# Norms of both output stages: a square root on ScalarE and a reciprocal on VectorE in place of a power on GpSimd

## The edit

The norms of both output stages no longer use GpSimd. ScalarE takes the square root of the variance, with eps as its bias (`deviation`, at the start of its iteration for the sums, at lag 6 for the tokens). VectorE takes the reciprocal of the root where it applies the norm, and no longer adds eps to the variance. GpSimd keeps the add and, in layer 0, the power of the mixture's own scale; the norm of the stage that projects the tokens is not touched.

```diff
--- before.py
+++ after.py
@@ -260,8 +260,10 @@
 
 class Norm:
 
-    def __init__(self, chip, carve, eps, banks, depth=2, zn=None, width=E, by_act=0, by_pool=False):
-        self.by_act, self.by_pool = by_act, by_pool
+    def __init__(self, chip, carve, eps, banks, depth=2, zn=None, width=E, by_act=0, by_pool=False, by_root=False):
+        self.by_act, self.by_pool, self.by_root = by_act, by_pool, by_root
+        if by_root:
+            self.root, self.rooted = carve(depth, G), Flow(chip, "norm_rooted")
         if by_pool:
             self.minus, self.raised = carve(depth, G), Flow(chip, "norm_raised")
         self.chip, self.banks, self.depth = chip, banks, depth
@@ -303,13 +305,18 @@
         dve.sem_inc(self.paced, 1)
         for t in range(G):
             last = dve.bn_aggr(self.mv[:, u, t, :], self.st[:, u % 2, t, :])
-        if self.by_pool:
+        if self.by_pool or self.by_root:
             self.agg.done(last)
             return
         last.then_inc(self.links, 1)
         dve.wait_ge(self.links, n + 1)
         self.agg.done(dve.scalar_tensor_tensor(self.var[:, u, :], self.mv[:, u, :, 1], self.gain,
                                                self.lift.to_broadcast([P, G]), ALU.mult, ALU.add))
+
+    def deviation(self, act, n, u):
+
+        self.agg.ready(act, n)
+        self.rooted.done(act.activation(self.root[:, u, :], self.mv[:, u, :, 1], ACT.Sqrt, bias=self.lift, scale=self.gain))
 
     def rstd(self, pool, n, u):
         if self.by_act:
@@ -326,6 +333,12 @@
             self.shifted.done(pool.tensor_tensor(self.shift[:, u, :], self.minus[:, u, :], self.r[:, u, :], ALU.mult))
 
     def apply(self, dve, src, n, u):
+        if self.by_root:
+            if self.by_act:
+                self.applied_act.free(dve, n)
+                dve.sem_inc(self.paced, 1)
+            self.rooted.ready(dve, n)
+            self.scaled.done(dve.reciprocal(self.r[:, u, :], self.root[:, u, :]))
         self.scaled.ready(dve, n)
         if self.by_act and not self.by_pool:
             self.shifted.done(dve.scalar_tensor_tensor(self.shift[:, u, :], self.mv[:, u, :, 0], -1.0,
@@ -872,7 +885,7 @@
     small = Carve(chip.small)
     before = chip.work[:, 12288:].rearrange("p (s g e) -> p s g e", s=RING, g=G)
     with chip.phase(f"{tag}_combine"):
-        norm = Norm(chip, small, (EPS_LN,), banks=(0, 1), width=C, by_act=3)
+        norm = Norm(chip, small, (EPS_LN,), banks=(0, 1), width=C, by_act=3, by_root=True)
         lin = Linear(chip, small, "w", [par["out"][0]], [(par["out"][1], E)], par["lnc_w"], par["lnc_b"], bank=2, copies=2)
         before_in = [chip.sem(f"before_in{k}") for k in range(RING)]
         w_pair = small(2 * E)
@@ -909,7 +922,6 @@
 
             @block.gpsimd
             def _(pool):
-                norm.open_pool(pool)
                 added.open(pool)
                 follow.open_pool(pool)
 
@@ -918,8 +930,7 @@
                     pool.sem_inc(norm.paced, 1)
                     gated.ready(pool, n)
                     added.done(pool.tensor_tensor(group(n), group(n), before[:, u, :, :], ALU.add))
-                engine_loop(pool, GROUPS, RING, [(lambda n, u: norm.rstd(pool, n, u % 2), 0), (add, 4)]
-                            + follow.gpsimd(pool))
+                engine_loop(pool, GROUPS, RING, [(add, 4)] + follow.gpsimd(pool))
 
             @block.vector
             def _(dve):
@@ -949,7 +960,8 @@
                 def keep(n, u):
                     projected.free(act, n)
                     norm.keep_raised(act, n, u % 2)
-                engine_loop(act, GROUPS, 4, [(lambda n, u: norm.apply_act(act, sums(n), n, u % 2), 0), (keep, 1)]
+                engine_loop(act, GROUPS, 4, [(lambda n, u: norm.deviation(act, n, u % 2), 0),
+                                             (lambda n, u: norm.apply_act(act, sums(n), n, u % 2), 0), (keep, 1)]
                             + follow.scalar(act))
 
             @block.tensor
@@ -981,7 +993,7 @@
 
     def begin(self, carve, complete):
         self.complete = complete
-        self.norm = Norm(self.chip, carve, (EPS_LN,), banks=(2, 3), depth=4, by_act=2)
+        self.norm = Norm(self.chip, carve, (EPS_LN,), banks=(2, 3), depth=4, by_act=2, by_root=True)
 
     def load(self, sp):
         pass
@@ -993,7 +1005,7 @@
         pass
 
     def open_pool(self, pool):
-        self.norm.open_pool(pool)
+        pass
 
     def open_vector(self, dve):
         pass
@@ -1005,7 +1017,7 @@
         self.norm.open_pe(pe)
 
     def gpsimd(self, pool):
-        return [(lambda n, u: self.norm.rstd(pool, n, u % 4), 7)]
+        return []
 
     def vector(self, dve):
         def stats(n, u):
@@ -1017,7 +1029,8 @@
     def scalar(self, act):
         def keep(n, u):
             self.norm.keep(act, n, u, out=self.xt[:, bass.ds(n * G, G), :].rearrange("p g n -> p (g n)"))
-        return [(lambda n, u: self.norm.apply_act(act, self.group(n), n, u), 8), (keep, 10)]
+        return [(lambda n, u: self.norm.deviation(act, n, u), 6),
+                (lambda n, u: self.norm.apply_act(act, self.group(n), n, u), 8), (keep, 10)]
 
     def tensor(self, pe):
         return [(lambda n, u: self.norm.turn(pe, n, u), 9)]
@@ -1036,7 +1049,7 @@
     def begin(self, carve, complete):
         chip, self.complete = self.chip, complete
         carve.at = self.mixture.tables
-        self.norm = Norm(chip, carve, (EPS_LN,), banks=(2, 2), depth=4, by_act=2)
+        self.norm = Norm(chip, carve, (EPS_LN,), banks=(2, 2), depth=4, by_act=2, by_root=True)
         self.logits = chip.banks[:, 3, 0:G * EXPERTS].rearrange("p (g e) -> p g e", g=G)
         self.wr = carve(EXPERTS)
         self.empty = carve(SLOTS * SLOT // P // GROUPS, ROW)
@@ -1100,7 +1112,7 @@
         def score(n, u):
             self.routed.ready(act, n)
             self.scored.done(act.copy(self.mixture.logits[:, bass.ds(n * G, G), :], self.logits))
-        return [(score, 12), (lambda n, u: self.norm.apply_act(act, self.group(n), n, u), 8), (keep, 10)]
+        return [(lambda n, u: self.norm.deviation(act, n, u), 6), (score, 12), (lambda n, u: self.norm.apply_act(act, self.group(n), n, u), 8), (keep, 10)]
 
     def open_scalar(self, act):
         super().open_scalar(act)
```

## What the kernel has to compute

```python
def _ln(x, w):                       # inside the block, over 64 channels
    m = jnp.mean(x, axis=-1, keepdims=True)
    v = jnp.mean((x - m) ** 2, axis=-1, keepdims=True)
    return (x - m) * jax.lax.rsqrt(v + EPS) * w
...
out = g * (_ln(block1 + block2, lnc_w) @ ws + bs) * z_mask
...
x = x + _L0_conv_ref(_ln_c(x), ...)
t = t + _L0_ffn_ref(_ln_t(t), ...)   # _ln_t: (v - m) / jnp.sqrt(s + eps) over 128 features
x = x + _L1_conv_ref(_ln_c(x), ...)
t = t + _L1_ffn_ref(_ln_t(t), ...)
```

## The kernel as it stood

| what | value |
|---|---|
| time, median of 3 runs | 2617.12 us (2604.1 to 2617.32) |
| the profiled execution: its own time | 2630.18 us |
| its span | 2628.5 us |
| granted TensorE clock, mean of the span | 0.818 |
| VectorE busy | 1445.6 us (55%) |
| ScalarE busy | 1224.6 us (47%) |
| GpSimd busy | 1268.4 us (48%) |
| adds of the output stage on GpSimd, layer 0 | 557.6 to 684.8 us of the span |
| adds of the output stage on GpSimd, layer 1 | 2042.9 to 2165.0 us of the span |

### One profiled run, no edit

The page is one execution under the profiler, slowest core; times in us unless marked ns, Lnnn a source line. Parts: engine busy times, 40 slices in busy tenths (PEclk is TensorE's granted clock), DMA queues, the critical chain, the costliest instruction groups (busy, mean ns, idle before and its releaser), DMA issues. The chain is left out here.

```text
span 2628.5 us, 49408 instructions
## 1 busy us (share of the span) xinstructions
PE 1834.4 (70%) x11807; PEld 1629.3 (62%) x11807; DVE 1445.6 (55%) x6074; ACT 1224.6 (47%) x3261; POOL 1268.4 (48%) x1687
## 2 busy tenths in 40 slices
PE   6867888858710000069998998656698658999996
PEld 5756787846610000068887887544598447998995
DVE  6966998769462111123333333289512895776666
ACT  4666988636400000045545555434300566776665
POOL 3556777459635666635544554466500770001220
PEclk9988999957655555579999999878755688999998
DMA  4022444255021111122222222065674210000003
GB/s 133 0 65 80 123 121 117 76 216 194 13 92 39 49 47 48 47 72 71 70 68 60 70 67 61 22 195 163 124 131 94 58 39 7 0 0 1 0 0 129
DMA packets 247729, 194.65 MB, mean 74 GB/s; under 512 B 93575, under 2 KB 209605, under 8 KB 247628
## 3 DMA queue, kind: packets, MB, share of 16 engines
q1 hardware_dynamic: 230220, 159.59, 21.8%
q0 software_dynamic: 17408, 33.87, 4.0%
HBM read 123.61 MB, written 71.86 MB: 74 GB/s over the span
## 5 line engine op out<-in xcount | busy, mean ns | idle before, releaser
L1436 POOL DMA_INDIRECT choices<-y,rows x288 | 286.0, 993 | 283.0 <-ACT y L1466 202.4
L1341 POOL DMA_INDIRECT sorted_tokens<-work x256 | 246.7, 964 | 159.4 <-DVE work L1325 80.1
L1499 PE MATMUL banks<-w,hidden 128*128 128x128 f32 x2304 | 275.1, 275 | 18.3 <-issue 18.1
L1499 PEld LDWEIGHTS banks<-w,hidden 128*128 128x128 f32 x2304 | 270.0, 192 | 24.5 <-issue 18.7
L1479 PE MATMUL banks<-ident,rows 128*128 128x128 f32 x288 | 47.5, 282 | 337.2 <-DMA rows<-sorted_tokens 327.5
L1479 PEld LDWEIGHTS banks<-ident,rows 128*128 128x128 f32 x288 | 35.3, 146 | 343.0 <-DMA rows<-sorted_tokens 327.6
L1556 PE MATMUL banks<-small 128*128 128x128 f32 x1536 | 239.6, 292 | 6.6 <-DVE small L1611 3.9
L323 POOL TENSOR_TENSOR small<-small 128x4 f32<-128x4 f32 x192 | 198.4, 1033 | 61.3 <-DVE small L311 61.3
L1452 ACT CAST z_hi<-banks 128x512 fp32r<-128x512 f32 x72 | 40.6, 564 | 397.9 <-PE banks L1479 397.9
L1622 POOL COPY work_again<-small 128x128 f32 x128 | 49.0, 383 | 363.5 <-DVE small L1611 363.5
L1549 PE MATMUL banks<-ab_tiles,small 128*128 (+1 forms) x1536 | 215.0, 277 | 6.0 <-DMA small<-L_ffn_V_o 6.0
(11 more groups left out here) (226 smaller groups left out, 4871.7 us busy)
## 6 DMA issues: line engine op xcount, KB each, us to landing
small<-L_conv_protein_pair SPq DMA_DIRECT2D x128, 256.0 KB
sorted_tokens<-work SPq DMA_DIRECT2D x32, 585.0 KB, 4.2
rows<-sorted_tokens SPq DMA_DIRECT2D x72, 260.0 KB
work_again<-choices SPq DMA_DIRECT2D x32, 512.0 KB, 3.8
work_again<-L_conv_protein_pair SPq DMA_DIRECT2D x32, 512.0 KB, 7.5
x_tiles<-x SPq DMA_DIRECT2D x32, 256.0 KB, 3.5
work<-x SPq DMA_DIRECT2D x32, 256.0 KB, 3.2
after_mixture<-x_tiles SPq DMA_DIRECT2D x32, 256.0 KB, 2.2
```

The costliest lines, as they stand in the source:

```text
L1341: pool.indirect_dma_start(out=self.sorted, out_offset=bass.IndirectOffsetOnAxis(ap=where[:, u, t, k:k + 1], axis=0), in_=rows[:, u, t, k, ...
L1436: pool.indirect_dma_start(out=self.out, out_offset=bass.IndirectOffsetOnAxis(ap=rows[:, u, t, E + 1:ROW].bitcast(U32), axis=0), in_=y[:, u ...
L1499: last = pe.matmul(out[:, t * P:(t + 1) * P], hidden[:, u % 2, h, t * P:(t + 1) * P], w2[:, u % 2, h * P:(h + 1) * P], start=h == 0 and t ...
```

## A guess before measuring

The prediction took VectorE to bind both output stages. Gains of 4 us on VectorE, 3 us of latency and 2 us in the first stage's tail, against 3 us of table loads, made 6 us less: 2611 us, from 2595 to 2624 us.

## On the chip

The kernel needs nearly the same time, 0.45% more.

The kernel takes 2628.59 us (median of 42 runs, 2609.03 to 2655.64) against 2617.49 us of the kernel before (42 runs, 2596.54 to 2642.16): a ratio of 1.0045, with a 95% interval of 1.0024 to 1.0065. It became slower by about half a per cent. Single executions of either kernel differ by more than that: the profiled one after the change took 2615.85 us, the one before 2630.18 us. So the two traces are read stage by stage, not by their spans. A ratio and its interval leave out the executions that took over 1.5% more than the fastest one of their kernel, while the times beside it are medians of all, so a ratio is not exactly the quotient of the two times; the traces of the change in layer 0 alone (both) and in layer 1 alone are of such longer executions.

A forecast was written before the change was run, and what follows sets the result against it.

The forecast's parts named there:

- up to three more table loads on ScalarE: On ScalarE, since Sqrt sits between other functions' stages: loads of 1.28 us each, 3 us against the gains.
- I expect none inside the loops: On ScalarE: no additional table loads within the loops.
- VectorE and not GpSimd binds both output stages: Both output stages: VectorE, busy 29.38 and 29.13 of 32 us, is the limit; GpSimd a close second in the first.
- A gain of 0.03 us per norm on VectorE: Both output stages, 128 norms: VectorE loses the variance and gains a reciprocal and a drain; 4 us gained in all.
- 3 us of latency: Start and end of each output stage: GpSimd's 1.02 us leaves, some 0.7 us net of the root, four times.
- 2 us in layer 0's tail: First output stage's tail, where VectorE thins out and GpSimd lags: a gain of perhaps 2 us.
- The named way to a slower time, a VectorE stalled by late roots: Output stages: late roots or exposed drains cost 0.15 us per norm, 19 us, giving 2636 us; slower by over 0.5%: 0.09.

## Afterwards

### Why the prediction was wrong

The prediction was 2611 us, from 2595 to 2624 us, as the sum of a few small gains and a few table loads; the time was 2628.59 us.

**The step that failed.** The prediction allowed for "up to three more table loads on ScalarE" and went on "I expect none inside the loops". It counted the loads outside the loops rightly: there are three more. But the first loop of the recurrent cell got two loads in each of its 8 iterations, 16 in all, ahead of a Tanh and a Sigmoid that the diff doesn't touch. The prediction looked for loads in the loops that take the roots, where there are none, and not in the next loop behind them. Before the change the Sigmoid of an earlier stage had left its table in ScalarE (the last load ahead of the cell is that one, at 1728.9 us), and the cell's loop found it there both from outside and from its own end. Now the loop is entered with the Sqrt's table and comes round with the Sigmoid's, and the program loads anew in its body.

**The main cause of the slower time** is these loads. A throwaway Sqrt ahead of the cell, put into the kernel before with nothing else changed, brought the same 16 loads and made the kernel slower by 1.14% (0.68% to 1.6%; 2654.43 us for 2622.95). A throwaway Sigmoid ahead of the cell, put into the changed kernel, left one load there, off the path, and the kernel came to 0.9955 of before (2612.41 us for 2622.95). In the traces the cell takes 424.1 us in place of 397.9, and 397.2 us with the Sigmoid ahead. The first load falls into time in which ScalarE waits for TensorE; the fifteen others, of 1.283 us, make 19.2 us. Most of the other 7 us goes with TensorE's restart: behind most pairs of loads, though not behind all, its granted clock falls from 1.00 to 0.50 for some 3 us or more. The Trainium skill, "ScalarE activation tables: per-element evaluation and per-set limits", section "Table sets in the compiler and the runtime", says that the back end places the loads per block; the loads in the untouched loop's body agree with that.

**VectorE and not GpSimd binds both output stages: right as far as it was tested.** With the change, VectorE is busy for 29.34 and 29.26 us of 32, as before, while GpSimd falls from 30.57 to 16.02 and from 24.39 to 8.92. Layer 0's stage takes 174.1 us, 174.0 before. With GpSimd's powers kept as idle work it takes 174.3 us. So GpSimd does not bind it; that VectorE does is read from its having the least room, as no run takes work off VectorE.

**A gain of 0.03 us per norm on VectorE, 3 us of latency, 2 us in layer 0's tail: not seen in the stages.** From an aggregate's end to the next apply VectorE takes 0.18 us before and after. Layer 0's stage gained nothing; layer 1's statistics take 136.6 to 137.9 us in three traces with the root there, and 138.9 to 139.8 in the others, some 2 us. Without the loads in the cell the changed kernel is faster by about half a per cent (0.9955), some 12 us and near the 9 us of these three terms. As far as the runs show that is luck: the stages in which the terms were to act account for 2 us of it.

**The named way to a slower time, a VectorE stalled by late roots: it did not happen.** In layer 0's stage the root is there 0.79 us before its reciprocal starts (622.56 and 623.35), and ScalarE keeps 1.27 us of idle time per group. Of the 128 reciprocals of both stages six waited for a root, 4.8 us in all.

**What stays open.** The loads cost more than the measured loss, so something gives time back. With layer 0's roots alone the kernel came to 0.9944 and 0.995 of before in two sets of runs, and to 0.9952 with GpSimd as busy as before. All three intervals lie below 1.000, so a gain of about half a per cent is likely, and it isn't GpSimd's freed time. But the kernel before moved by as much from set to set (its medians were 2617.49, 2622.95 and 2627.32 us), and it is not shown that the gain is layer 0's own: layer 1's roots alone, with the Sigmoid ahead of the cell, gave 0.9968 with an interval of 0.992 to 1.0015, in which 0.995 lies too. Layer 0's own stage is no shorter: 173.2 to 174.4 us in the five traces with its roots, 173.9 to 174.2 us in the three without. What varies from trace to trace is the scatter of the tokens and the experts, which follow: 348.7 to 367.0 us and 532.8 to 542.3 us in the five with layer 0's roots, 365.6 to 370.2 us and 538.2 to 554.8 us in the three without. The ranges overlap, and in both traces of layer 0's roots alone the scatter, 367.0 and 366.1 us, is no shorter than before. Where the gain comes from no run here shows.

### What to carry to other kernels

A new function on ScalarE can change the table with which a later stage is entered, so look for the next loop behind it: if that loop is entered with another table than the one it ends on, loads can appear in its body, on each pass. Check the count of table loads of the whole kernel, not of the stage that was changed, and put ahead of that loop a throwaway activation of the function whose table it ends on, in time in which ScalarE waits. And an engine that is busy for 95% of a stage need not bind it: where another stage with the same work runs at the same pace with that engine a quarter idle, the limit is elsewhere.

### What the runs showed of the hardware

**A table load on a recurrence can cost more than itself, when TensorE's clock falls behind it.** Stretches of 2 us after the change, around another pair of loads (2200.61 and 2202.28):

```profile
2200.00:2202.00 2.00, 2.00 (x19) 1.91 (x19) 0.75 (x3) 1.68 (x3) 0.00 (x0) 1.00 0.00 0
2202.00:2204.00 2.00, 0.49 (x5) 0.30 (x3) 0.02 (x1) 1.98 (x4) 0.00 (x0) 1.00 0.00 0
2204.00:2206.00 2.00, 0.69 (x5) 0.69 (x6) 1.53 (x6) 1.29 (x5) 0.00 (x0) 0.95 0.00 0
2206.00:2208.00 2.00, 2.00 (x11) 2.00 (x11) 1.19 (x6) 1.39 (x5) 0.00 (x0) 0.50 0.00 0
2208.00:2210.00 2.00, 2.00 (x15) 2.00 (x14) 1.06 (x4) 0.88 (x3) 0.00 (x0) 0.70 0.00 0
2210.00:2212.00 2.00, 2.00 (x20) 2.00 (x20) 1.08 (x4) 1.51 (x6) 0.00 (x0) 1.00 0.00 0
```

TensorE, busy in the first stretch at a granted clock of 1.00 (2.4 GHz), has 0.49 and 0.69 us of work in the next two, as it waits behind the loads. Then the clock is at 0.50 (1.2 GHz) for a stretch, and at 0.70 on average in the one behind it, though TensorE is full by then. An iteration of 16 half-steps takes 28.1 us on average ((2341.19 - 2172.48) / 6) in place of 24.35 us (2236.87 - 2212.52): 3.8 us more for two loads of 1.283 us, 2.6 us. Most of the remaining 1.2 us is the restart: by the Tanh's starts one half-step behind the loads takes 2.37 us (2206.35 to 2208.72) where others take 1.51.

The clock does not fall behind every pair. Around the loads at 2256.78 and 2258.45 of the same trace TensorE has about as little work, and the clock stays at 1.00:

```profile
2258.00:2260.00 2.00, 0.66 (x6) 0.47 (x5) 0.00 (x0) 1.97 (x4) 0.00 (x0) 1.00 0.00 0
2260.00:2262.00 2.00, 0.52 (x4) 0.52 (x5) 1.39 (x6) 1.45 (x6) 0.00 (x0) 1.00 0.00 0
2262.00:2264.00 2.00, 2.00 (x19) 1.91 (x19) 1.35 (x5) 1.27 (x5) 0.00 (x0) 1.00 0.00 0
```

That iteration takes 27.05 us (2283.83 - 2256.78), 2.7 us more than before, little more than the two loads themselves. The other five whole ones take 28.1 to 29.3 us. Why the clock stayed up there is not shown.

**The same work at two clocks.** The 128 products ahead of layer 0's stage, before and after the change:

```profile
511.00:537.00 26.00, 25.80 (x128) 25.61 (x128) 5.00 (x8) 0.00 (x0) 0.00 (x0) 0.54 0.00 1
```

```profile
509.00:524.00 15.00, 14.46 (x128) 14.37 (x128) 5.33 (x8) 0.00 (x0) 0.00 (x0) 1.00 0.01 1
```

The code is the same and stands ahead of all that changed, and yet it took 26 us in one execution at a granted clock of 0.54 and 14.5 us in the other at 1.00. Both lengths turned up in traces with and without the root. This one stage puts 11 us between two executions, as much as the measured loss. Together with the scatter and the experts, which were 16.9 and 7.6 us shorter in the trace after the change, it outweighs the cell's 26.2 us, so that the spans of two single traces said faster (2614.1 us for 2628.5) where the medians say slower.
